# Attention slots in a fused layer: the weighted values leave PSUM by a plain copy and are scaled later, the query sums move into the slot before their use, and the filler matmuls are spread anew

**Profile.** One profiled execution on the slowest core, in us unless ns is written; L12 is line 12 of the kernel. 1 busy time (PEld: TensorE's weight loads), 2 busy tenths in 40 slices (PEclk: granted clock), 3 DMA queues, 4 the chain that ended last, 5 costly groups with the idle time before them and its releaser, 6 DMA issues.

```text
span 3488.7 us, 43836 instructions; the slowest of 8 cores (3440.0 to 3488.7 us)
## 1 busy us (share of the span) xinstructions
PE 3283.3 (94%) x15558; PEld 1509.6 (43%) x15808; DVE 1107.2 (32%) x1801; ACT 1000.4 (29%) x1195; POOL 349.1 (10%) x286
## 2 busy tenths in 40 slices
PE   5998788889999998899999999989999999999999
PEld 2443334444444443344444444434444444444444
DVE  5652455566666667211111110111111111110111
ACT  2442556667778887100000110000000101100000
POOL 1000001121111111111111110010000010000000
PEclk9999779999999999999999999999999999999999
DMA  9444534462222216466765674688355556663775
GB/s 220 149 142 86 95 118 118 103 178 84 75 79 73 73 63 174 49 79 55 108 83 42 73 62 56 85 93 101 65 38 37 37 37 41 41 45 26 90 102 87
DMA packets 334499, 293.65 MB, mean 84 GB/s; under 512 B 206288, under 2 KB 284496, under 8 KB 321360
## 3 DMA queue, kind: packets, MB, share of 16 engines
q0 software_dynamic: 284320, 146.98, 40.6%
q1 hardware_dynamic: 45360, 127.08, 11.1%
q10 hardware_dynamic: 4608, 16.78, 1.7%
HBM read 483.90 MB, written 54.53 MB: 154 GB/s over the span
## 4 chain that ended last, share of the span: by engine, by line
PE 76%; ACT 4%; DMA 4%; issue 2%; DVE 2%; another core or an unknown queue 1%; ACTq 0%; DVEq 0%; POOL 0%; POOLq 0%; SPq 0%
PE psS L983 19%; PE psS L989 19%; PE psS L1015 9%; PE psF L840 6%; PE psF L857 5%; PE psF L1015 5%; PE psAV L1015 5%; PE psS L909 4%; PE psAV L925 4%; ACT pr L1199 2%; DMA wos<-wo 2%; DMA dbuf<-dw 1%; DVE acc L1081 1%; ACT psS L1185 1%
## 5 line engine op out<-in xcount | busy, mean ns | idle before, releaser
L983 PE MATMUL psS<-yT,gbuf 128*128 128x512 bf16 x3009 | 690.9, 380 | 4.7 <-DVE yT L1113 1.4
L989 PE MATMUL psS<-yT,ubuf 128*128 128x512 bf16 x3007 | 690.1, 379 | 3.4
L1199 ACT ACTIVATE pr<-psS,biasC 128x1024 bf16<-128x1024 f32 (+3 forms) x640 | 614.3, 984 | 252.1 <-PE psS L909 210.6
L1263 ACT ACTIVATE gact<-psS,gs_sb 128x512 bf16<-128x512 f32 x192 | 131.9, 687 | 1587.1 <-PE psS L983 1587.1
L983 PEld LDWEIGHTS psS<-yT,gbuf 128*128 128x128 fp8e4 x3072 | 300.7, 98 | 363.5 <-issue 4.6
L989 PEld LDWEIGHTS psS<-yT,ubuf 128*128 128x128 fp8e4 x3072 | 300.6, 98 | 362.4
L909 PE MATMUL psS<-qh,khat 128*128 128x512 bf16 (+3 forms) x1258 | 347.3, 357 | 46.4 <-ACT qr L1190 34.9
L1081 DVE TENSOR_TENSOR acc<-acc,pr 128x1024 bf16<-128x1024 bf16 (+3 forms) x544 | 333.9, 614 | 106.7 <-ACT pr L1199 56.5
L925 PE MATMUL psAV<-pr,vtok 128*128 128x512 bf16 (+3 forms) x1257 | 342.1, 354 | 20.7 <-DVE pr L1065 14.7
L1150 DVE SCALAR_TENSOR_TENSOR fuse_lo<-psS,us_sb,gact 128x512 bf16<-128x512 f32 x128 | 96.1, 751 | 771.4 <-PE psS L989 771.4
L857 PE MATMUL psF<-wos,at 128*128 128x512 bf16 x1008 | 277.8, 385 | 22.8 <-DMA wos<-wo 18.3
(11 more groups left out here) (94 smaller groups left out, 2272.8 us busy)
## 6 DMA issues: line engine op xcount, KB each, us to landing
xrow<-x SPq DMA_DIRECT2D x32, 1024.0 KB, 8.1
wqs<-wqd POOLq DMA_DIRECT2D x24, 1024.0 KB, 11.2
wos<-wod POOLq DMA_DIRECT2D x24, 1024.0 KB, 8.4
gbuf<-gw POOLq DMA_DIRECT2D x48, 512.0 KB, 9.4
ubuf<-uw POOLq DMA_DIRECT2D x48, 512.0 KB, 14.0
dbuf<-dw POOLq DMA_DIRECT2D x48, 512.0 KB, 9.7
pc<-x SPq DMA_DIRECT2D x64, 256.0 KB, 3.0
x1d<-pc SPq DMA_DIRECT2D x64, 256.0 KB, 3.2
```

The source lines that it names most:

```text
L983: mm = pe.matmul(GB[n % 2], gbuf[w].bitcast(FP8)[:, dc * 256 + sub * 128:dc * 256 + (sub + 1) * 128], yT[2 * hf + tc2][:, dc * 512:(dc + 1 ...
L989: mm = pe.matmul(UB[n % 2], ubuf[w].bitcast(FP8)[:, dc * 256 + sub * 128:dc * 256 + (sub + 1) * 128], yT[2 * hf + tc2][:, dc * 512:(dc + 1 ...
L1199: act.activation(out=pair(pr[n % 4][:, :])[:, :, c0:512], in_=pair(psS[e % 2][:, :])[:, :, c0:512], func=AF.Exp, bias=biasC[:, 0:1], scale ...
L1263: act.activation(out=gact[n % 2][:, :], in_=GB[n % 2], func=AF.Silu, scale=gs_sb[:, icg:icg + 1]).then_inc(a_silu, 1)
```

**Starting point.**

| | before |
|---|---|
| time, median of 3 runs | 3478.42 us (3473.91 to 3494.02) |
| profiled execution, its own time | 3490.24 us |
| span of its slowest core (core 6) | 3488.7 us |
| spans of the eight cores | 3440.0 to 3488.7 us |
| granted TensorE clock, mean of a core | 0.978 to 0.988 |
| TensorE matmul busy | 3283.3 us, 94% |
| VectorE busy | 1107.2 us, 32% |
| ScalarE busy | 1000.4 us, 29% |
| chain of waits: TensorE's share | 76% |

**Reference program.**

```python
x = x + attn(layernorm(x), Wq, Wk, Wv, Wo, q_gamma, k_gamma)     # x: (4, 4096, 2048)
x = x + ffn(layernorm(x), gate_w, up_w, down_w, scales)          # 2048 -> 6144 -> 2048, fp8 weights

# attn, 16 query heads, 4 key heads, 128 wide
q = rmsnorm(x @ Wq) * q_gamma ; k = rmsnorm(x @ Wk) * k_gamma ; v = x @ Wv
scores = where(causal, q k^T / sqrt(128), min)
out = softmax(scores) @ v
return out @ Wo + x
```

**Change tried.** After the last step of a slot VectorE waited for the reciprocal of the weight sums (`rl`) and multiplied `psAV` by it into `at`. Now it copies `psAV` into a new SBUF tile `av` (`take_values`), TensorE's next slot waits for that copy, and the product `av * rl` (`attend`) is made behind step 3 of the next slot. `acc`, which held two slots' running sums, is now one slot's. The sums of the squared queries of slot g + 1 are taken in step 1 of slot g (before: those of slot g + 2, three steps after that query's last filler), their ScalarE passes with them, and the product that makes `qh` comes behind step 3. No fillers are issued ahead of the first step any more (before: 16); steps 0 and 1 get 8 each and the rest are spread to the slot's second to last step (in the first eight slots all 32 were issued by step 1 before). In odd slots from 9 on the output pieces come before the query's fillers. The ring's numbers and the waits follow.

```diff
@@ -55,35 +55,39 @@
     return ends
 
 
-def fill_span(g):
-    return 2 if g < 8 else slot_keys(g) - (8 if g >= 30 else 3)
+Q_STAT = 1
 
 
 def fill_done(g, it):
 
+
     n = fill_ends(g)[-1]
-    return 16 + (n - 16) * min(it + 1, fill_span(g)) // fill_span(g)
+    if it < 2:
+        return 8 * (it + 1)
+    last = slot_keys(g) - (9 if g >= 30 else 2)
+    return 16 + (n - 16) * (min(it, last) - 1) // (last - 1)
 
 
 def fill_end(g, j):
 
-    it = -1
+    it = 0
     while fill_done(g, it) < fill_ends(g)[j]:
         it += 1
     return it
 
 
-def q_stat_it(g):
-    return fill_end(g, 1) + 3
-
-
 def fill_base(g):
     return 4 + 2 * min(g, 30) + 2 * max(0, g - 8) + 6 * max(0, g - 30)
 
 
+def output_first(g):
+
+    return g >= 8 and g % 2 == 1
+
+
 def q_no(g):
 
-    return 2 * g if g < 2 else fill_base(g - 2)
+    return 2 * g if g < 2 else fill_base(g - 2) + 2 * output_first(g - 2)
 
 
 FF0 = fill_base(NSLOT) + 4
@@ -95,7 +99,7 @@
         i = w - 48
         return FF0 + i + 2 * min(max(i - 8, 0), 4)
     g = 8 + w // 2
-    return fill_base(g) + 2 * has_q(g) + w % 2
+    return fill_base(g) + 2 * (has_q(g) and not output_first(g)) + w % 2
 
 
 def tp_no(k):
@@ -124,7 +128,7 @@
 
 def entry_base(g):
 
-    return 5 + steps_before(g) + g + min(g, 30)
+    return 4 + steps_before(g) + 2 * g
 
 
 def sum_entry(g):
@@ -135,14 +139,15 @@
     if s >= 3:
         it = s - 3
     elif g == 0:
-        return 2 + s
+        return 1 + s
     else:
         g, it = g - 1, slot_keys(g - 1) - 3 + s
-    return entry_base(g) + it + (has_q(g) and it >= q_stat_it(g))
+    return entry_base(g) + it + (g < 31 and it >= Q_STAT)
 
 
 def q_entry(g):
-    return g if g < 2 else entry_base(g - 2) + q_stat_it(g - 2)
+
+    return entry_base(g - 1) + Q_STAT if g else 0
 
 
 def sums_per_slot(k):
@@ -580,7 +585,8 @@
     at = [sb("at0", DC * 512, BF16, 64 * KB), sb("at1", DC * 512, BF16, 112 * KB)]
     wos = [sb(f"wos{i}", 8 * 512, BF16, (128 + 8 * i) * KB) for i in range(2)]
     pr = [sb(f"pr{i}", 1024, BF16, (144 + 2 * i) * KB) for i in range(4)]
-    acc = [[sb(f"acc{i}{j}", 1024, BF16, (152 + 4 * i + 2 * j) * KB) for j in range(2)] for i in range(2)]
+    acc = [sb(f"acc{i}", 1024, BF16, (152 + 2 * i) * KB) for i in range(2)]
+    av = sb("av", 1024, F32, 156 * KB)
     qraw = sb("qraw", 1024, F32, 160 * KB)
     qsq = sb("qsq", 1024, BF16, 164 * KB)
     qr = sb("qr", 1024, F32, 168 * KB)
@@ -627,6 +633,7 @@
     d_qh = semaphore("d_qh")
     d_mask = semaphore("d_mask")
     d_sum = semaphore("d_sum")
+    d_av = semaphore("d_av")
     d_at = semaphore("d_at")
     d_bn2 = semaphore("d_bn2")
     d_mv2 = semaphore("d_mv2")
@@ -874,11 +881,13 @@
                     yield
 
             def fillers(g):
-                if has_q(g):
+                if has_q(g) and not output_first(g):
                     yield from query(g + 2)
                 if g >= 8:
                     yield from output(2 * g - 16)
                     yield from output(2 * g - 15)
+                if has_q(g) and output_first(g):
+                    yield from query(g + 2)
                 if g >= 30:
                     for k in range(6 * (g - 30), 6 * (g - 29)):
                         yield from transposed(k)
@@ -920,7 +929,7 @@
                 else:
                     pe.wait_ge(a_ring, score_entry(g, s) + 1)
                 if s == 0 and g:
-                    pe.wait_ge(d_at, g)
+                    pe.wait_ge(d_av, g)
                 for hd in range(2):
                     mm = pe.matmul(psAV[:, hd * 512 + c0:(hd + 1) * 512],
                                    vtok[:, kb * 512 + (hg // 2) * 128:kb * 512 + (hg // 2 + 1) * 128],
@@ -935,7 +944,7 @@
                 for hd in range(2):
                     for b in range(nb):
                         mm = pe.matmul(psS[e % 2][:, hd * 512:(hd + 1) * 512], ones[:, :],
-                                       acc[g % 2][b][:, hd * 512:(hd + 1) * 512], start=b == 0, stop=b == nb - 1)
+                                       acc[b][:, hd * 512:(hd + 1) * 512], start=b == 0, stop=b == nb - 1)
                 mm.then_inc(t_ring, 1)
 
             fill(query(0), 32)
@@ -943,16 +952,14 @@
             fill(q1, 16)
             query_sums(0)
             fill(q1, 16)
-            query_sums(1)
             for s in range(3):
                 scores(0, s)
             for g in range(NSLOT):
                 k = slot_keys(g)
                 work = fillers(g)
-                fill(work, fill_done(g, -1))
                 for it in range(k):
-                    if has_q(g) and it == q_stat_it(g):
-                        query_sums(g + 2)
+                    if g < 31 and it == Q_STAT:
+                        query_sums(g + 1)
                     if it + 3 < k:
                         scores(g, it + 3)
                     elif g + 1 < NSLOT:
@@ -1024,12 +1031,13 @@
         def _(dve):
             def fill_out(g, j):
 
-                if has_q(g) and j < 2:
-                    query_out(g + 2, j)
+                q0 = 2 * output_first(g)
+                if has_q(g) and q0 <= j < q0 + 2:
+                    query_out(g + 2, j - q0)
                 elif g >= 30 and j >= 2:
                     transposed_out(6 * (g - 30) + j - 2)
                 else:
-                    output_out(2 * g - 16 + j - 2 * has_q(g))
+                    output_out(2 * g - 16 + j % 2)
 
             def query_out(g, hd):
                 f = q_no(g) + hd
@@ -1066,30 +1074,36 @@
 
             def sum_up(g, s):
                 n, c0, b = steps_before(g) + s, col0(s), s // 16
-                a = pair(acc[g % 2][b][:, :])[:, :, c0:512]
+                a = pair(acc[b][:, :])[:, :, c0:512]
                 p = pair(pr[n % 4][:, :])[:, :, c0:512]
                 if s < 8:
                     dve.wait_ge(d_mask, 8 * g + s + 1)
                 else:
                     dve.wait_ge(a_ring, score_entry(g, s) + 1)
                 if s % 16 == 1:
-                    if s == 1 and g >= 2:
-                        dve.wait_ge(t_ring, sum_entry(g - 2) + 1)
+                    if s == 1 and g:
+                        dve.wait_ge(t_ring, sum_entry(g - 1) + 1)
                     dve.tensor_tensor(a, pair(pr[(n - 1) % 4][:, :])[:, :, c0:512], p, ALU.add).then_inc(d_sum, 1)
                 else:
                     dve.wait_ge(d_sum, sum_no(g, s) - 1)
                     dve.tensor_tensor(a, a, p, ALU.add).then_inc(d_sum, 1)
 
+            def take_values(g):
+                dve.wait_ge(t_av, steps_before(g) + slot_keys(g))
+                if g:
+                    dve.wait_ge(d_at, g)
+                dve.tensor_copy(av[:, :], psAV[:, :]).then_inc(d_av, 1)
+
             def attend(g):
                 qc, hg = divmod(g, 8)
                 dve.wait_ge(a_ring, sum_entry(g) + 1)
-                dve.wait_ge(t_av, steps_before(g) + slot_keys(g))
+                dve.wait_ge(d_av, g + 1)
                 if hg == 0 and qc >= 2:
                     dve.wait_ge(t_fill, fill_base(8 * qc))
                 if qc == 1 and hg == 0:
                     dve.wait_ge(t_fill, q_no(3) + 2)
                     dve.wait_ge(wq4_out, 32)
-                dve.tensor_tensor(at[qc % 2][:, 2 * hg * 512:(2 * hg + 2) * 512], psAV[:, :], rl[:, :], ALU.mult).then_inc(d_at, 1)
+                dve.tensor_tensor(at[qc % 2][:, 2 * hg * 512:(2 * hg + 2) * 512], av[:, :], rl[:, :], ALU.mult).then_inc(d_at, 1)
 
             def second_mean(b, n):
                 dve.wait_ge(d_bn2, n)
@@ -1113,31 +1127,36 @@
                 dve.tensor_copy(dst[:, 8 * h:8 * h + 8, (b % 4) * 128:(b % 4 + 1) * 128],
                                 blocks8(psF[f % 2].bitcast(BF16)[:, 0:1024])).then_inc(d_fill, 1)
 
-            for g in range(2):
-                query_out(g, 0)
-                query_out(g, 1)
-                query_hat(g)
+            query_out(0, 0)
+            query_out(0, 1)
+            query_hat(0)
+            query_out(1, 0)
+            query_out(1, 1)
             for g in range(NSLOT):
                 k = slot_keys(g)
                 if g:
-                    attend(g - 1)
+                    take_values(g - 1)
                 for s in range(k):
                     if s < 8:
                         masked(g, s)
                     if s % 16:
                         sum_up(g, s)
+                    if s == Q_STAT + 2:
+                        if g:
+                            attend(g - 1)
+                        if g < 31:
+                            query_hat(g + 1)
                     for j in range(len(fill_ends(g))):
-                        if fill_end(g, j) + 1 == s:
+                        if max(fill_end(g, j) + 1, Q_STAT + 2) == s:
                             fill_out(g, j)
                     for k2 in range(16):
                         if apply_step(k2) == (g, s):
                             second_apply(k2)
-                    if has_q(g) and s == q_stat_it(g) + 2:
```

(11 more changed lines are left out.)

**Estimate beforehand.** The prediction took TensorE to limit the attention slots, with 106 us idle there. Its terms, 25 + 15 + 8 + 10 = 58 us less 5 us for new waits, gave 3478 - 53 = 3425 us, range 3395 to 3460.

**After the run.** The kernel now needs 2.4% less time.

| | before | after |
|---|---|---|
| time, median | 3478.42 us (3 runs; 3481.43 us with a fourth) | 3389.09 us (4 runs, 3383.0 to 3423.25) |
| ratio to before, 95% interval | | 0.9758, 0.972 to 0.9797 |
| span of the slowest core | 3488.7 us | 3386.3 us |
| spans of the eight cores | 3440.0 to 3488.7 us | 3359.6 to 3386.3 us |
| TensorE matmul busy | 3283.3 us, 94% | 3254.3 us, 96% |

The change made the kernel 2.4% faster.

What follows compares the result with a forecast made beforehand.

Steps and rivals of the forecast that it cites:

- Of 34.9 us behind the query roots about 25 go: Mid-slot in attention: scores held back by ScalarE's two query-sum passes; about 25 of 34.9 us of waits saved.
- The estimate of 5.7 us of ScalarE against 6 us of TensorE at the head: Slot's head after the change: ScalarE's pairs and narrow weight passes need 5.7 us, TensorE has about 6 us of work.
- the 0.3 us a slot kept back: Slot's head: 0.3 us of waiting a slot assumed to remain, so about 25 of 34.9 us go.
- About 15 of 23.6 us on VectorE, by the copy and the spread fillers: Attention's waits for masks (14.7 us) and weight sums (8.9 us): plain copy and spread fillers save about 15 us.
- About 8 of 18.3 us for the first slices of Wo: Odd slots: output pieces first give a Wo slice half a slot longer to arrive, saving about 8 of 18.3 us.
- The clock, 10 us: First eight slots: fewer gaps lift the granted clock of 0.80; 10 of 133 us of busy time saved.
- 5 us for new waits: Allowance for new waits caused by the change, no place named: 5 us taken off the summed gain.
- The rival: Slot heads crowded in masked steps stall 4 us more than the middle saves, 32 slots: about 3500 us; slower 0.05.
- The copy's price: New plain copy in each slot: 1.2 us by the same-sized pass, lying under the fillers.

**Why the prediction had the side right and the size too small.**

The time, 3389 us, lies 6 us below the lower end of the range (3395 us); a gain of 53 us was forecast and 89 us came. By the paired ratio it is 84 us, or 3394 us.

The main cause of the gain: in the old order TensorE had too little to do beside the two ScalarE passes over the query sums, in the middle of each slot; it waited 34.9 us for their result and, in the slots of 8 steps, ran at a lower clock after the gaps. In the new order these passes lie at the slot's head with 8 fillers (matmuls of other work) beside them, and 0.4 us of the waits are left. The number that shows it comes from two kernels, both the new one without the plain copy, that differ only in 8 fillers beside these passes: without them TensorE waited 57.7 us for the query roots and the kernel took 3452 to 3470 us, with them 0.4 us and 3404 to 3416 us. Some 40 of these 45 us stand also on the two cores where the clock was nearly the same. The plain copy is what makes it cheap. It shortens what the head's fillers must cover, from two ScalarE passes and a product to one copy of 1.22 us, so that 8 of 16 are free for the query pair; without it, and with 24 fillers at the head, the slots took 17 us more. Alone in the kernel before the copy gave nothing (ratio 1.0027). No run put fillers beside the passes at their old place, so it isn't shown that they had to move.

Point by point:

- *Of 34.9 us behind the query roots about 25 go.* The mechanism was right, the term too small: 0.4 us are left. The estimate of 5.7 us of ScalarE against 6 us of TensorE at the head held (from the first pass to the last root 5.7 us in the slot that was read), and the 0.3 us a slot kept back weren't needed.
- *About 15 of 23.6 us on VectorE, by the copy and the spread fillers.* The size held: waits for masks and running sums fell from 14.7 + 8.9 to 7.7 + 2.9 us. The reason was right for the fillers: with those of the first eight slots bunched again in two steps, slots 1 to 7 took 18.5 us more and the waits for masks rose from 7.7 to 17.6 us. For the copy it holds only in the new order, where the kernel without it, with more fillers at the head, had 16.4 us of them. Alone in the kernel before the copy raised them, from 15.9 to 32.4 us on one core.
- *About 8 of 18.3 us for the first slices of Wo (4 to 18 us by core), by putting the output's fillers first in odd slots.* Right mechanism, too small: all of it went, with 3.8 us of a later slice. With the order undone alone, slots 8 to 15 took 222 to 238 us instead of 215 us.
- *The clock, 10 us.* A term that was mis-sized. The row quoted for matmuls 0.43 us apart has 16 fillers in 4.56 us, 0.285 us each on average; only its first are 0.43 us apart, which is the lower of the clock's two levels, 1.2 GHz. At 2.4 GHz they are 0.216 us apart. Busy time in slots 1 to 7 fell from 104.4 to 88.5 us on core 3, 16 us, at a clock of 0.87 before and 1.00 after. On core 6, the slowest before, whose 0.80 the prediction read, it was 112.8 us at 0.78, 24 us above the new kernel's; that core's clock was at 0.81 even between its falls, which fewer gaps needn't lift. That the clock is a cost of its own is shown: the kernel before with 84 matmuls added in the gaps of slots 1 to 7, results unused, ran those slots in 125.1 instead of 132.8 us, at a clock of 1.00. By the Trainium skill, page "TensorE: Matmul & The Clock Gate", section "HAM oscillation — how this bites in real kernels", a loop that waits in each round pays for the fall of the clock in each round anew. The trace before agrees, with a clock of 0.87 over slots 1 to 7 on core 3.
- *Left out: the stretch up to slot 0's weight sums.* The prediction's windows began at 377 us. Before, the sums of both first queries came ahead of the first scores, and TensorE waited 4.4 us for the second one's squares on core 3; now only the first one's do. On the median core that stretch fell from 45.2 to 33.7 us, 11.5 us, and nothing in the sum stood for it.
- *5 us for new waits.* Too few: the last two slots' transposes waited 5.1 us for their rows before and 16.3 us after, 11 us on the slowest cores, and slot 31 is 1.6 us longer. No run isolated why the rows came later.

The low terms and the one left out all point the same way, and the new waits took back 6 us more than allowed. The rival, slot heads so crowded that each stalls by 4 us more than the slot's middle saves, didn't appear: a slot of 8 steps takes 93.2 / 7 = 13.3 us, against 19.0 us before. Its time of about 3500 us didn't follow from its own terms either: 4 us in 32 slots are 128 us, which gives 3606 us.

The gain shrinks with the slot's length: 5.7 us a slot with 8 steps, 2.7 with 16, 1.5 with 24, 0.5 with 32. Part of this the waits before explain: on core 3 those for the query roots were 14.1 us in slots 1 to 7 and 4.3 us in slots 24 to 30. The prediction took the same from every slot; the waits of 2.1 us are in the slots whose fillers had run out. In slots 1 to 7 of that core, of 37 us gained, 16 us are busy time at the higher clock and 21 us idle time, 14 us of them behind the query roots.

The copy's price is as forecast by the same-sized product, 1.22 us. The Trainium skill, page "VectorE: DVE Perf Modes", section "Why PSUM operands drop a tier", says that a float32 operand in PSUM holds VectorE to its basic rate. The trace agrees: the copy of 1024 columns has one operand less than the product of the same size, but takes no less, 1.22 us.

**What to carry to other kernels.**

Count, for each pair of passes that TensorE must wait out, the filler work that stands beside it, not the filler work of the slot: 8 matmuls of 0.216 us a slot were worth 40 to 45 us more in the right step than in the later ones. The change that frees an accumulator early paid here only where the fillers that had covered it were put to use elsewhere (17 us, against nothing alone). And a test of one part of a change has to leave the rest's cover in place, or it measures the hole it makes.

**What the runs showed of the hardware.**

TensorE's clock fell after some gaps and not after others. Before, with waits of up to 2.2 us in each of slots 1 to 7 (27.6 us in 130.5 us on core 3), it was 0.87 there; with the new order but the fillers bunched in two steps (18.8 us of waits in 111.7 us, none over 1.6 us) it was 0.99. A longest wait near 2 us isn't enough by itself: without the copy and with no fillers beside the query sums each of slots 1 to 7 had one wait of 1.9 us for the query roots (16.5 us of waits in 105 us), and the clock was 1.00. Before, each of them had two waits of 1.5 to 2.2 us close together, one for a mask and one for the query roots.

Apart from that, cores can have a clock of 0.81 for a stretch while they are busy, and both cores of a pair (0 and 1, 2 and 3 and so on) had it at nearly the same times. In the kernel with the odd slots' order undone, core 7 (first) and core 5 ran the stage ahead of attention, the same code, with these windows (the number before DMA's share is the granted clock):

```profile
100.00:280.00 180.00, 177.22 (x924) 84.92 (x923) 101.66 (x156) 71.14 (x133) 0.00 (x0) 0.84 0.41 141
```

```profile
100.00:280.00 180.00, 169.58 (x1021) 85.78 (x1019) 109.39 (x167) 77.54 (x148) 0.00 (x0) 0.99 0.38 130
```

Cores 6 and 7 started attention at 344 and 349 us there, the others at 319 to 326 us. A stretch of that kind lay over the first slots of cores 6 and 7 before (0.78 on core 6), and made slots 1 to 7 take 141 us there instead of 130 to 133 us; this part of the slowest core's gain can't be put down to the change. The new kernel's slowest execution, 3423.25 us, had cores 0 and 1 at a mean clock of 0.981 and 0.983, the others 0.990 or more. In the kernel without the copy and without fillers beside the query sums every core had such stretches, of 3 to 15 us, on cores 2 and 3 about one a slot. The Trainium skill, page "TensorE: Matmul & The Clock Gate", section "Seeing it yourself", states that dense matmuls on three cores of a die bring the whole die's clock to 13/16 (0.81) and hold it there while the load lasts. The level is the one measured here; the rest differs in the profiled executions before and after: all eight cores ran the feed-forward stage, over 2000 us of nearly unbroken matmuls, at a mean clock of 1.00. What sets such a stretch off, no run here shows.
